# Adjacency loads moved to GpSimd, converted to bf16 in the transfer, in a two-layer graph attention kernel

## The chip, the cores and the metric

One core of one Trainium2 chip. The metric is the device time of one execution, in microseconds. Before the change: 1522.26 us, the median of 3 runs (1521.56 to 1523.56).

## The reference

Two layers of graph attention over the same graph of 8192 nodes with 64 features each. `adj` is an 8192 x 8192 matrix of int32 zeros and ones (256 MB), the same for both layers.

```python
def layer(x, adj, W, a, slope):            # layer 0: slope 0.2, layer 1: slope 0.01
    h = maximum(layernorm(x), 0)
    Wh = h @ W                             # 8192 x 64
    e = leaky_relu((Wh @ a1)[:, None] + (Wh @ a2)[None, :], slope)
    e = where(adj > 0, e, very_negative)
    return x + elu(softmax(e, axis=1) @ Wh)
```

## The kernel before, in words

The scores are a sum of a row term and a column term, so the exponential of the leaky ReLU is one of two products: a "steep" one where the sum is positive, a "shallow" one elsewhere. Which of the two holds is a sign, and whether the edge exists is a mask bit. For each row tile of 128 nodes the kernel builds two 0/1 matrices (edge and positive sum; edge and not positive) and multiplies each with prepared values on TensorE: `product(k, 0)` into `acc_steep`, `product(k, 1)` into `acc_shallow`, 64 matmuls of 128 x 130 columns each. There are 64 row tiles in each of the two layers.

A row tile of the adjacency, 128 x 8192, is worked in 8 chunks of 1024 columns. In layer 0 a chunk goes through these steps:

- SyncE (SP) loads it as int32, 512 KB, into one of 8 slots of `adj_in` (`load_adj`, L217 to L223), once the chunk that lay there has been compared (`mask_ready`).
- VectorE compares it with zero and writes an fp8 mask into one of 4 slots of `mask` (`masks`, L733 to L744).
- ScalarE writes the signs of the chunk's score sums as bf16 into one of 4 slots of `sign` (`signs`, L348 to L354).
- TensorE packs mask and signs into 16-bit words, with 16 tiny matmuls whose weights are the 128 x 128 blocks of mask and signs and whose moving operand is a column block of powers of two (`pack_chunk`, L510 to L528). The end of a chunk raises `chunk_packed`. One chunk is packed after every 16 matmuls of a product: during `product(k, 0)` chunks 4 to 7 of tile k+1, during `product(k, 1)` chunks 0 to 3 of tile k+2.
- VectorE and ScalarE read the words out of PSUM (L405 to L407, L787 to L792), VectorE splits them in two (L802 to L806) and unpacks them into the two fp8 matrices (`unpack`, L808 to L823, 8 operations each).

The packed mask words of all tiles stay in SBUF (`packed_adj`), so that layer 1 loads no adjacency and makes no masks.

The end of a row tile: ScalarE scales the two sums out of PSUM (L392, L393), VectorE adds and divides them (`epilogue`, L836 to L862), GpSimd and ScalarE compute the ELU and add the residual. GpSimd's part is `rows(k)`, L271 to L295, in program order: issue the load of the old rows `x_in` (L275), wait for VectorE's epilogue (`epi`, L278), minimum (L280, which releases ScalarE's `negative_exp`, L412) and maximum (L281), wait for `x_in` to have landed (L284), add (L286), wait for ScalarE's exponential and add it (L292, which releases VectorE's next epilogue through `out_ready`), issue the store (L295). A DMA issued by an engine is a step in that engine's program: GpSimd's are handled in its order between its operations, and all of GpSimd's use one queue; SP's use another.

The order on each engine is written out by hand: every engine has a `tile(k)` with its steps in a fixed order, in a hardware loop over k. ScalarE in its tile k makes the signs of tile k+1 (chunks 4 to 7) and of tile k+2 (chunks 0 to 3), and between them `scaled_sums` and `negative_exp(k-1)`. VectorE in its tile k runs masks of k+1 and k+2 in between unpacking, reading words and `epilogue(k-1)`.

Before the loop each layer has a serial start: layer norm of x in four parts (loaded by SP, L247), features on TensorE, maxima, exponential factors, thresholds (stored to DRAM and broadcast back, L259), values. In layer 1, `adj_in` and `mask` serve as scratch for it (`scratch`, `small`).

Of the kernel before, what the change touches and what calls it, by code (L numbers as in the profile page):

```python
# [25 lines left out]
P = 128  # L26
# [3 lines left out]
CHUNK = CHUNK_BLOCKS * P  # L30
ADJ_SLOTS = 8
MASK_SLOTS = 4
SIGN_SLOTS = 4
# [22 lines left out]
def two_layer_graph_attention(nc, x, adj, W0, a0, W1, a1, identity_in, powers_in, out):  # L56
# [19 lines left out]
    with ExitStack() as ctx:  # L76
# [48 lines left out]
        small = []  # L125
        for space in (packed[:, 0:TILES * TW // 2].bitcast(F32), mask[:].rearrange("p a b -> p (a b)").bitcast(F32)):
# [86 lines left out]
        def _(sp):  # L213
            sp.dma_start(identity[:], identity_in).then_inc(consts_in, 16)
            sp.dma_start(powers_f[:], powers_in).then_inc(consts_in, 16)

            def load_adj(k):  # L217
                for c in range(CHUNKS):

                    sp.wait_ge(mask_ready, CHUNKS * k + (c - ADJ_SLOTS + 1))  # L220
                    sp.dma_start(adj_in[:, c % ADJ_SLOTS, :],
                                 adj[bass.ds(k * P, P), c * CHUNK:(c + 1) * CHUNK]
                                 ).then_inc(adj_loaded[c % ADJ_SLOTS], 16)  # L223

            for l, (W, a, _) in enumerate(LAYERS):
                ts, hs = scratch[l]
                cols, sd, wT, dT = small[l]
                src = (x if l == 0 else x1).rearrange("(b p) f -> p b f", p=P)
                def load_params():
                    for q in range(2):  # L230
                        sp.dma_start(w_twice[q * F:(q + 1) * F, :], W).then_inc(params_in, 16)
                        sp.dma_start(wpair[q * F:(q + 1) * F, q, 0:F], W).then_inc(params_in, 16)
                    sp.dma_start(a_cols[:], a.rearrange("(t o) u -> o (t u)", t=2),
                                 allow_slow_non_contiguous=True).then_inc(params_in, 16)

                if l == 1:
# [11 lines left out]
                if l == 0:  # L248
                    for c in range(CHUNKS):
                        sp.dma_start(adj_in[:, c, :], adj[0:P, c * CHUNK:(c + 1) * CHUNK]).then_inc(adj_loaded[c], 16)  # L250
# [9 lines left out]
                if l == 0:  # L260
                    with sp.Fori(1, TILES) as k:
                        load_adj(k)


        @block.gpsimd
        def _(pool):
            for l in range(2):
                src = x if l == 0 else x1
# [187 lines left out]
        def _(pe):  # L456
            pe.wait_ge(consts_in, 32)
            for l in range(2):
# [50 lines left out]

                def pack_chunk(k, c):  # L510
                    n = l * TILES * CHUNKS + k * CHUNKS + c
# [34 lines left out]

                def chunks(k, c0, c1):
                    return [(k, c) for c in range(c0, c1)]

                H = HALF_CHUNKS  # L550

                def tile(k, narrow, next1=True, next2=True):
                    product(k, 0, narrow, chunks(k + 1, H, CHUNKS) if next1 else [])
                    product(k, 1, narrow, chunks(k + 2, 0, H) if next2 else [])

                def tiles(narrow):
                    product(0, 0, narrow, chunks(1, 0, CHUNKS))
                    product(0, 1, narrow, chunks(2, 0, H))
                    with pe.Fori(1, TILES - 2) as k:
                        tile(k, narrow)  # L560
                    tile(TILES - 2, narrow, next2=False)
                    tile(TILES - 1, narrow, next1=False, next2=False)

                for c in range(CHUNKS):
                    pack_chunk(0, c)
                pe.wait_ge(values_ready, l + 1)
# [10 lines left out]
        def _(dve):  # L577
# [42 lines left out]
            for l, (_, _, slope) in enumerate(LAYERS):  # L620
# [111 lines left out]
                nc.vector.tensor_copy(mean_wh[:], acc[1][:, 0:F])  # L732
                def masks(k, *chunks):  # L733
# [12 lines left out]
                masks(0, *range(HALF_CHUNKS))  # L746

# [116 lines left out]

                def tile(k, narrow, first=False, next1=True, next2=True):
                    H = HALF_CHUNKS
                    if not first:
                        shallow_sums(k - 1)
                    if next1:
                        masks(k + 1, H, H + 1)  # L870
                    unpack(k, 1)
                    if next1:
                        read_words(k + 1, 0)
                        masks(k + 1, H + 2)
                    if not first:
                        epilogue(k - 1, narrow)
                    if next1:
                        masks(k + 1, H + 3)
                    if next2:
                        masks(k + 2, 0, 1, 2)  # L880
                    if next1:
# [3 lines left out]
                    if next2:  # L885
                        masks(k + 2, 3)

                dve.wait_ge(thr_stored, 16 * (l + 1))
                dve.wait_ge(values_ready, l + 1)
                masks(0, *range(HALF_CHUNKS, CHUNKS))  # L890
                read_words(0, 0)
                masks(1, 0, 1, 2)
                read_words(0, 1)
                split_words(0)
                unpack(0, 0)
                masks(1, 3)

                def tiles(narrow):
                    tile(0, narrow, first=True)
                    with dve.Fori(1, TILES - 2) as k:  # L900
                        tile(k, narrow)
                    tile(TILES - 2, narrow, next2=False)
                    tile(TILES - 1, narrow, next1=False, next2=False)

# [40 lines left out]
```

## Time and profile before

| | |
|---|---|
| runs | 1522.26 us median, 1521.56 to 1523.56 (3 runs) |
| profiled execution: span | 1520.1 us |
| busy: TensorE, VectorE, ScalarE, GpSimd | 1340.8, 1301.2, 1271.4, 413.1 us |
| adjacency loads | 512 of 512 KB, issued by SP, median 5.0 us to landing |
| GpSimd's loads and stores of rows | 4 x 64 of 32 KB |

The profile is one execution. A row of the timeline gives the start and the length of an instruction or of a run of equal ones, both in us from the start of the span, and behind it, in brackets, how long the engine was idle before and what ended that. A row of the stretches gives the busy time of each engine in a stretch, the clock that TensorE was granted (1.00 is full), the mean busy share of the 16 DMA engines and what they moved. PE is TensorE's matmuls, PEld its weight loads, DVE is VectorE, ACT ScalarE, POOL GpSimd, SPq the transfers that SP issues. In the span the start of layer 0 takes up to about 84 us, layer 0's loop up to about 860 us, the start of layer 1 up to about 930 us, and the rest is layer 1's loop.

### The profile page before, as it was taken

To read this page: it belongs to the slowest core of one execution; us is meant where nothing else is said; L and a number is where in the kernel's file an instruction comes from. 1 tells how busy PE (TensorE), PEld (TensorE's weight loads), DVE (VectorE), ACT (ScalarE), POOL (GpSimd) and SP (SyncE) were. 2 spreads that over 40 slices of the span, in tenths; PEclk is the share of its full clock that TensorE was granted. 3 is DMA by queue.
4 is the path that set the end of the run, shared out by engine and by line. 5 is a ranking of instruction groups with operands and counts; after the bars stand their busy time and mean duration, and the time that the engine had idled before them with its cause. 6 is when DMAs were issued, how large, how long until landed. Compare 5 with 4: busy or idle time off the path is not lost.

```text
span 1520.1 us, 79027 instructions
## 1 busy us (share of the span) xinstructions
PE 1340.8 (88%) x28890; PEld 1311.3 (86%) x28890; DVE 1301.2 (86%) x4199; ACT 1271.4 (84%) x1765; POOL 413.1 (27%) x772
## 2 busy tenths in 40 slices
PE   3289999999999999999999646999999999999997
PEld 3179888888888888888888536999999999999997
DVE  7889999999999999999999986777777777777775
ACT  3578888788888888888888349999999999999994
POOL 0002333222233332222333200223332233323233
PEclk9589999999999999999999867999999999999999
DMA  6499999999999999999999220000000000000000
GB/s 170 167 335 356 354 349 353 346 351 356 351 352 349 350 351 346 356 351 353 351 349 347 66 112 4 7 7 7 7 8 8 7 7 7 8 8 7 7 7 10
DMA packets 100417, 290.16 MB, mean 191 GB/s; under 512 B 29984, under 2 KB 30240, under 8 KB 99872
## 3 DMA queue, kind: packets, MB, share of 16 engines
q1 hardware_dynamic: 92192, 281.32, 52.3%
q0 software_dynamic: 8192, 8.40, 1.6%
q8 instruction: 20, 0.33, 0.1%
q14 instruction: 13, 0.11, 0.0%
HBM read 285.41 MB, written 4.26 MB: 191 GB/s over the span
## 4 chain that ended last, share of the span: by engine, by line
PE 86%; issue 5%; DVE 4%; ACT 0%; POOL 0%; DVEq 0%; POOLq 0%; ACTq 0%
PE acc_steep L538 33%; PE acc_shallow L538 32%; PE pack L525 20%; PE feat L494 1%; DVE mask L597 0%; ACT sign L353 0%; DVE mask L607 0%; DVE adj_in L751 0%; DVE adj_in L715 0%; DVE adj_in L713 0%; DVE work L821 0%; DVE adj_in L617 0%; DVE adj_in L599 0%; PE turn L481 0%; DVE total L851 0%
## 5 line engine op out<-in xcount | busy, mean ns | idle before, releaser
L353 ACT ACTIVATE sign<-thresholds,s_row 128x1024 bf16<-128x1024 f32 x1024 | 1084.6, 1143 | 3.0 <-PE pack L525 3.0
L538 PE MATMUL acc_steep<-steep_values,work 128*128 128x130 f16 x8192 | 564.8, 220 | 13.4 <-DVE work L821 7.3
L538 PE MATMUL acc_shallow<-shallow_values,work 128*128 128x130 f16 x8192 | 559.0, 220 | 1.0 <-issue 1.0
L538 PEld LDWEIGHTS acc_steep<-steep_values,work 128*128 128x128 fp8e4 x8192 | 484.1, 97 | 17.4 <-issue 17.3
L538 PEld LDWEIGHTS acc_shallow<-shallow_values,work 128*128 128x128 fp8e4 x8192 | 480.7, 97 | 0.0
L525 PE MATMUL pack<-powers,sign 128*128 128x8 bf16 x8192 | 440.6, 166 | 13.2 <-ACT sign L353 8.9
L525 PEld LDWEIGHTS pack<-powers,sign 128*128 128x128 bf16 x8192 | 386.6, 96 | 13.9 <-issue 13.9
L743 DVE TENSOR_SCALAR mask<-adj_in 128x1024 fp8e4<-128x1024 int32 x512 | 339.8, 712 | 15.0 <-DVE e_mid L861 11.8
L525 PE MATMUL pack<-powers,mask 128*128 128x8 bf16 x4096 | 265.3, 166 | 68.3 <-issue 53.6
L280 POOL TENSOR_SCALAR e_mid<-e_mid 128x64 f32<-128x64 f32 x128 | 78.7, 615 | 904.8 <-DVE e_mid L861 904.8
L525 PEld LDWEIGHTS pack<-powers,mask 128*128 128x128 fp8e4 x4096 | 243.1, 96 | 88.6 <-issue 88.5
L821 DVE TENSOR_SCALAR work<-steep_words 128x512 uint16<-128x512 uint16 x1024 | 229.3, 293 | 0.0
L821 DVE TENSOR_SCALAR work<-shallow_words 128x512 uint16<-128x512 uint16 x1024 | 217.3, 284 | 0.2
L791 DVE TENSOR_SCALAR sign_words<-pack 128x256 uint16<-128x256 f32 x192 | 80.0, 417 | 28.7 <-PE pack L525 28.6
L392 ACT ACTIVATE sums<-acc_shallow,scale_c 128x65 f32<-128x65 f32 x64 | 20.2, 316 | 98.5 <-PE acc_shallow L538 98.5
L281 POOL TENSOR_SCALAR e_mid<-e_mid 128x64 f32<-128x64 f32 x128 | 99.0, 774 | 0.0
L832 DVE TENSOR_SCALAR sums<-acc_shallow,scale_c 128x65 f32<-128x65 f32 x64 | 18.4, 287 | 85.7 <-PE acc_shallow L538 85.7
L802 DVE TENSOR_TENSOR steep_words<-packed_adj,sign_words 128x512 uint16<-128x512 uint16 x128 | 54.6, 426 | 28.9 <-DVE sign_words L791 28.1
L851 DVE TENSOR_REDUCE total<-sums 128x65 f32<-128x260 f32 x128 | 76.9, 601 | 0.1
L292 POOL TENSOR_TENSOR x_out<-e_mid 128x64 f32<-128x64 f32 x128 | 58.8, 460 | 29.5 <-POOL e_mid L286 27.8
L286 POOL TENSOR_TENSOR e_mid<-e_mid,x_in 128x64 f32<-128x64 f32 x128 | 51.5, 402 | 30.8 <-POOL e_mid L281 28.8
L805 DVE TENSOR_TENSOR shallow_words<-packed_adj,steep_words 128x512 uint16<-128x512 uint16 x128 | 55.5, 433 | 4.4
(166 smaller groups left out, 782.1 us busy)
## 6 DMA issues: line engine op xcount, KB each, us to landing
adj_in<-in_adj SPq DMA_DIRECT2D x512, 512.0 KB, 5.0
thresholds<-threshold SPq DMA_DIRECT2D x4, 2048.0 KB, 9.4
x_in<-in_x POOLq DMA_DIRECT2D x64, 32.0 KB, 5.4
x_after_layer<-x_out POOLq DMA_DIRECT2D x64, 32.0 KB, 6.1
x_in<-x_after_layer POOLq DMA_DIRECT2D x64, 32.0 KB, 1.9
out_x<-x_out POOLq DMA_DIRECT2D x64, 32.0 KB, 1.8
packed_adj<-in_x SPq DMA_DIRECT2D x2, 512.0 KB, 5.4
adj_in<-x_after_layer SPq DMA_DIRECT2D x2, 512.0 KB, 5.8
```

What stands on the lines that cost most here:

```text
L280: nc.gpsimd.tensor_scalar(e_mid[:, 1, :], e_mid[:, 0, :], 0.0, None, ALU.min).then_inc(neg_ready, 1)
L281: nc.gpsimd.tensor_scalar(e_mid[:, 3, :], e_mid[:, 0, :], 0.0, -1.0, ALU.max, ALU.add).then_inc(elu_step, 1)
L292: nc.gpsimd.tensor_tensor(x_out[:], e_mid[:, 3, :], e_mid[:, 2, :], ALU.add).then_inc(out_ready, 1)
L353: nc.scalar.activation(sign[:, c % SIGN_SLOTS, :], thresholds[:, c * CHUNK:(c + 1) * CHUNK], ACT.Sign, bias=s_row[:, bass.ds(k, 1)]).then_ ...
L525: mm = pe.matmul(pack[half][:, kind, at * WORDS:(at + 1) * WORDS], tiles[:, c % slots, b * P:(b + 1) * P], powers[:], start=True, stop=True)
L538: mm = pe.matmul(acc[w][:, 0:values.shape[2] * C1], work[:, w, b, :], values[:, b, :, :].rearrange("p t c -> p (t c)"), start=(b == 0), st ...
L743: nc.vector.tensor_scalar(mask[:, c % MASK_SLOTS, :], adj_in[:, c % ADJ_SLOTS, :], 0.0, None, ALU.is_gt, saturate=False).then_inc(mask_rea ...
L791: nc.vector.tensor_scalar(sign_words[:, half * HW:(half + 1) * HW], pack[half][:, 1, :], float(2 ** BITS - 1), 0.5, ALU.add, ALU.mult).the ...
L802: nc.vector.tensor_tensor(steep_words[:], here, sign_words[:], ALU.bitwise_and).then_inc(split_step, 1)
L805: nc.vector.tensor_tensor(shallow_words[:], here, steep_words[:], ALU.bitwise_xor).then_inc(split_step, 1)
L821: ins = nc.vector.tensor_scalar(to[:, :, b * WORDS:(b + 1) * WORDS], words, shift, TWO_TWICE, op, ALU.bitwise_and)
L851: ins = nc.vector.tensor_reduce(total[:], sums[:, 0:parts, :].rearrange("p t c -> p c t"), AX.X, ALU.add)
```

## The change

GpSimd issues the adjacency loads instead of SP, into 16 bf16 slots (two row tiles, 32 KB a partition as before); the transfer converts int32 to bf16. VectorE compares with zero in place, bf16 to bf16, and TensorE reads the mask there; the fp8 `mask` and its 4 slots are gone, and layer 1's small scratch gets a place of its own (`late`). A slot is loaded again when TensorE has packed the chunk that lay there, two tiles earlier. The loops of the four engines step two tiles at a time, so that the slot's half (`side`) is a constant. Row tiles 0 and 1 are loaded from the first microsecond on, tile 2 as tile 0 is packed; then tile 3 ahead of `rows(0)`, and in the loop the loads of tile k+3 stand ahead of `rows(k)`.

```diff
-ADJ_SLOTS = 8
-MASK_SLOTS = 4
+ADJ_SLOTS = 16
...
-        adj_in = sb("adj_in", [P, ADJ_SLOTS, CHUNK], I32)
-        mask = sb("mask", [P, MASK_SLOTS, CHUNK], FP8)
+        adj_in = sb("adj_in", [P, ADJ_SLOTS, CHUNK], BF16)
+        late = sb("late", [P, 10 * BLOCKS + 2 * P], F32)
...
-            def load_adj(k):
-                for c in range(CHUNKS):
-
-                    sp.wait_ge(mask_ready, CHUNKS * k + (c - ADJ_SLOTS + 1))
-                    sp.dma_start(adj_in[:, c % ADJ_SLOTS, :],
-                                 adj[bass.ds(k * P, P), c * CHUNK:(c + 1) * CHUNK]
-                                 ).then_inc(adj_loaded[c % ADJ_SLOTS], 16)
...
-                    sp.wait_ge(mask_ready, CHUNKS * TILES - HALF_CHUNKS)
+                    sp.wait_ge(chunk_packed, CHUNKS * (TILES - 1))
...
         @block.gpsimd
         def _(pool):
+            def load_adj(k, side):
+                for c in range(CHUNKS):
+                    if isinstance(k, int) and k < 2:
+                        rows_of_k = slice(k * P, (k + 1) * P)
+                    else:
+                        pool.wait_ge(chunk_packed, CHUNKS * (k - 2) + c + 1)
+                        pool.nop(nofuse=True)
+                        rows_of_k = bass.ds(k * P, P)
+                    slot = CHUNKS * side + c
+                    pool.dma_start(adj_in[:, slot, :], adj[rows_of_k, c * CHUNK:(c + 1) * CHUNK]
+                                   ).then_inc(adj_loaded[slot], 16)
+
+            load_adj(0, 0)
+            load_adj(1, 1)
+            load_adj(2, 0)
...
-                rows(0, first=(l == 0))
-                with pool.Fori(1, TILES) as k:
+                if l == 1:
+                    rows(0)
+                    with pool.Fori(1, TILES) as k:
+                        rows(k)
+                    continue
+                load_adj(3, 1)
+                rows(0, first=True)
+                with pool.Fori(0, (TILES - 4) // 2) as j:
+                    load_adj(2 * j + 4, 0)
+                    rows(2 * j + 1)
+                    load_adj(2 * j + 5, 1)
+                    rows(2 * j + 2)
+                for k in range(TILES - 3, TILES):
                     rows(k)
...
-                        for kind, tiles, slots in ((0, mask, MASK_SLOTS), (1, sign, SIGN_SLOTS)):
+                        for kind, tiles, slot in ((0, adj_in, CHUNKS * side + c), (1, sign, c % SIGN_SLOTS)):
...
-                                           tiles[:, c % slots, b * P:(b + 1) * P], powers[:],
+                                           tiles[:, slot, b * P:(b + 1) * P], powers[:],
...
-                        n = k * CHUNKS + c
-                        loads = CHUNKS // ADJ_SLOTS * k + c // ADJ_SLOTS + 1
-                        dve.wait_ge(adj_loaded[c % ADJ_SLOTS], 16 * loads)
-                        if not (isinstance(k, int) and n < MASK_SLOTS):
-                            dve.wait_ge(chunk_packed, n - (MASK_SLOTS - 1))
+                        slot = CHUNKS * side + c
+                        dve.wait_ge(adj_loaded[slot], 8 * (k - side) + 16)
                         dve.nop(nofuse=True)
-                        nc.vector.tensor_scalar(mask[:, c % MASK_SLOTS, :], adj_in[:, c % ADJ_SLOTS, :], 0.0, None,
-                                                ALU.is_gt, saturate=False).then_inc(mask_ready, 1)
+                        nc.vector.tensor_scalar(adj_in[:, slot, :], adj_in[:, slot, :], 0.0, None,
+                                                ALU.is_gt).then_inc(mask_ready, 1)
```

## Rows read from the trace of the kernel before

**Rows 1.** By stretch: length, PE, PEld, DVE, ACT, POOL busy; clock, DMA share, GB/s.
```profile
200.00:400.00 200.00, 183.75 (x4227) 177.82 (x4225) 189.41 (x558) 165.97 (x248) 62.33 (x102) 1.00 0.98 351
...
2.00:10.00 8.00, 0.00 (x0) 0.00 (x0) 3.56 (x4) 1.16 (x2) 0.19 (x1) 1.00 1.17 210
20.00:26.00 6.00, 2.63 (x11) 2.26 (x12) 5.83 (x10) 1.17 (x6) 0.00 (x0) 1.00 1.02 411
58.00:60.00 2.00, 0.00 (x0) 0.00 (x0) 1.96 (x3) 1.00 (x2) 0.00 (x0) 0.50 1.05 451
...
104.00:108.00 4.00, 2.85 (x65) 2.54 (x63) 3.74 (x10) 4.00 (x8) 2.44 (x5) 1.00 0.91 303
```

**Rows 2.** Waits, 200 to 800 us: total, times, longest; last SP's queue.
```profile
POOL e_mid L280 <- DVE e_mid L861: 344.5, 50, 7.0
ACT sums L392 <- PE acc_shallow L538: 75.6, 49, 1.6
...
DVE mask L743 <- DVE e_mid L861: 9.7, 50, 0.2
...
SPq L221 <- DVE mask L743: 359.2, 148, 3.5
```

**Rows 3.** Timeline of DVE in one tile of layer 0.
```profile
698.08 2.75 DVE L743 TENSOR_SCALAR mask<-adj_in 128x1024 fp8e4<-128x1024 int32 x4 [0.19 <-DVE e_mid L861]
...
706.02 1.70 DVE L821 TENSOR_SCALAR work<-shallow_words 128x512 uint16<-128x512 uint16 x8
```

**Rows 4.** Timeline of PE in the same tile.
```profile
700.68 1.09 PE L538 MATMUL acc_shallow<-shallow_values,work 128*128 128x130 f16 x16
...
702.01 1.09 PE L538 MATMUL acc_shallow<-shallow_values,work 128*128 128x130 f16 x16
```

**Rows 5.** Timeline of GpSimd in layer 0: first row tile, one turn, row tile 60.
```profile
103.10 0.87 POOL L280 TENSOR_SCALAR e_mid<-e_mid 128x64 f32<-128x64 f32 x1 [100.91 <-DVE e_mid L861]
...
698.06 0.87 POOL L280 TENSOR_SCALAR e_mid<-e_mid 128x64 f32<-128x64 f32 x1 [7.00 <-DVE e_mid L861]
...
699.80 0.49 POOL L286 TENSOR_TENSOR e_mid<-e_mid,x_in 128x64 f32<-128x64 f32 x1 [0.23 <-POOL e_mid L281]
...
701.67 0.62 POOL L295 DMA_DIRECT2D x_after_layer<-x_out  x1 [0.65 <-POOL x_out L292]
702.65 0.55 POOL L275 DMA_DIRECT2D x_in<-in_x  x1 [0.36 <-issue]
...
831.62 0.87 POOL L280 TENSOR_SCALAR e_mid<-e_mid 128x64 f32<-128x64 f32 x1 [7.01 <-DVE e_mid L861]
```

**Rows 6.** Weight loads of the packing, 200 to 800 us.
```profile
L525 PEld LDWEIGHTS pack<-powers,mask 128*128 128x128 fp8e4 x3161 | 187.2, 95 | 58.7 <-issue 58.7
...
L525 PEld LDWEIGHTS pack<-powers,sign 128*128 128x128 bf16 x3161 | 176.6, 96 | 0.0
```

**Rows 7.** Landing of x_in: 200 to 800 us, then 1000 to 1400 us.
```profile
DMA to landing us min/median/max: 4.3/5.3/5.8
...
DMA to landing us min/median/max: 1.9/1.9/2.1
```

**Rows 8.** Timeline of GpSimd in layer 1, one turn.
```profile
1189.68 0.38 POOL L280 TENSOR_SCALAR e_mid<-e_mid 128x64 f32<-128x64 f32 x1 [4.85 <-DVE e_mid L861]
...
1190.70 0.32 POOL L286 TENSOR_TENSOR e_mid<-e_mid,x_in 128x64 f32<-128x64 f32 x1 [0.23 <-POOL e_mid L281]
...
1192.33 0.63 POOL L295 DMA_DIRECT2D out_x<-x_out  x1 [0.65 <-POOL x_out L292]
1193.39 0.55 POOL L275 DMA_DIRECT2D x_in<-x_after_layer  x1 [0.42 <-issue]
```

**Rows 9.** The two long issues of GpSimd.
```profile
789.36 3.99 POOL L295 DMA_DIRECT2D x_after_layer<-x_out  x1 [3.38 <-issue]
...
1385.87 1.53 POOL L295 DMA_DIRECT2D out_x<-x_out  x1 [3.37 <-issue]
```

**Rows 10.** The start: DVE's wait for x's third part.
```profile
12.16 1.75 DVE L597 TENSOR_REDUCE packed_adj<-packed_adj 128x24 f32<-128x1536 f32 x1 [0.50 <-DMA packed_adj<-in_x]
```

More of the change, by code:

```diff
@@ L125, in two_layer_graph_attention @@
         small = []
-        for space in (packed[:, 0:TILES * TW // 2].bitcast(F32), mask[:].rearrange("p a b -> p (a b)").bitcast(F32)):
+        for space in (packed[:, 0:TILES * TW // 2].bitcast(F32), late[:]):
             space = space[:, space.shape[1] - 10 * BLOCKS - 2 * P:]
@@ L247, in _ @@
                     sp.dma_start(ts[:, b0:b1, :], src[:, b0:b1, :]).then_inc(x_loaded[h], 16)
-                if l == 0:
-                    for c in range(CHUNKS):
-                        sp.dma_start(adj_in[:, c, :], adj[0:P, c * CHUNK:(c + 1) * CHUNK]).then_inc(adj_loaded[c], 16)
                 sp.wait_ge(dT_ready, l + 1)
@@ L508, in _, with pack_chunk @@
                 pe.matmul(acc[1][:, 0:F], mean_lhs[:], w_twice, start=True, stop=True).then_inc(mean_done, 1)
-                def pack_chunk(k, c):
+                def pack_chunk(k, c, side):
                     n = l * TILES * CHUNKS + k * CHUNKS + c
@@ L545, in product, with chunks, tile @@
                             pack_chunk(*packing[b // share])
-                def chunks(k, c0, c1):
-                    return [(k, c) for c in range(c0, c1)]
+                def chunks(k, c0, c1, side):
+                    return [(k, c, side) for c in range(c0, c1)]
                 H = HALF_CHUNKS
-                def tile(k, narrow, next1=True, next2=True):
-                    product(k, 0, narrow, chunks(k + 1, H, CHUNKS) if next1 else [])
-                    product(k, 1, narrow, chunks(k + 2, 0, H) if next2 else [])
+                def tile(k, side, narrow, next1=True, next2=True):
+                    product(k, 0, narrow, chunks(k + 1, H, CHUNKS, 1 - side) if next1 else [])
+                    product(k, 1, narrow, chunks(k + 2, 0, H, side) if next2 else [])
                 def tiles(narrow):
[L557 to L562, printed above, removed]
+                    product(0, 0, narrow, chunks(1, 0, CHUNKS, 1))
+                    product(0, 1, narrow, chunks(2, 0, H, 0))
+                    with pe.Fori(0, (TILES - 4) // 2) as j:
+                        tile(2 * j + 1, 1, narrow)
+                        tile(2 * j + 2, 0, narrow)
+                    tile(TILES - 3, 1, narrow)
+                    tile(TILES - 2, 0, narrow, next2=False)
+                    tile(TILES - 1, 1, narrow, next1=False, next2=False)
                 for c in range(CHUNKS):
-                    pack_chunk(0, c)
+                    pack_chunk(0, c, 0)
                 pe.wait_ge(values_ready, l + 1)
@@ L732, in _, with masks @@
                 nc.vector.tensor_copy(mean_wh[:], acc[1][:, 0:F])
-                def masks(k, *chunks):
+                def masks(k, side, *chunks):
                     if l == 1:
@@ L736, in masks @@
                     for c in chunks:
-                        n = k * CHUNKS + c
-                        loads = CHUNKS // ADJ_SLOTS * k + c // ADJ_SLOTS + 1
-                        dve.wait_ge(adj_loaded[c % ADJ_SLOTS], 16 * loads)
-                        if not (isinstance(k, int) and n < MASK_SLOTS):
-                            dve.wait_ge(chunk_packed, n - (MASK_SLOTS - 1))
+                        slot = CHUNKS * side + c
+                        dve.wait_ge(adj_loaded[slot], 8 * (k - side) + 16)
                         dve.nop(nofuse=True)
-                        nc.vector.tensor_scalar(mask[:, c % MASK_SLOTS, :], adj_in[:, c % ADJ_SLOTS, :], 0.0, None,
-                                                ALU.is_gt, saturate=False).then_inc(mask_ready, 1)
-                masks(0, *range(HALF_CHUNKS))
+                        nc.vector.tensor_scalar(adj_in[:, slot, :], adj_in[:, slot, :], 0.0, None,
+                                                ALU.is_gt).then_inc(mask_ready, 1)
+                masks(0, 0, *range(HALF_CHUNKS))
                 def cut_values(narrow):
@@ L862, in epilogue, with tile @@
                                                         ALU.mult, ALU.add))
-                def tile(k, narrow, first=False, next1=True, next2=True):
+                def tile(k, side, narrow, first=False, next1=True, next2=True):
                     H = HALF_CHUNKS
@@ L869, in tile @@
                     if next1:
-                        masks(k + 1, H, H + 1)
+                        masks(k + 1, 1 - side, H, H + 1)
                     unpack(k, 1)
@@ L873, in tile @@
                         read_words(k + 1, 0)
-                        masks(k + 1, H + 2)
+                        masks(k + 1, 1 - side, H + 2)
                     if not first:
@@ L877, in tile @@
                     if next1:
-                        masks(k + 1, H + 3)
+                        masks(k + 1, 1 - side, H + 3)
                     if next2:
-                        masks(k + 2, 0, 1, 2)
+                        masks(k + 2, side, 0, 1, 2)
                     if next1:
@@ L885, in tile @@
                     if next2:
-                        masks(k + 2, 3)
+                        masks(k + 2, side, 3)
                 dve.wait_ge(thr_stored, 16 * (l + 1))
                 dve.wait_ge(values_ready, l + 1)
-                masks(0, *range(HALF_CHUNKS, CHUNKS))
+                masks(0, 0, *range(HALF_CHUNKS, CHUNKS))
                 read_words(0, 0)
-                masks(1, 0, 1, 2)
+                masks(1, 1, 0, 1, 2)
                 read_words(0, 1)
@@ L895, in _ @@
                 unpack(0, 0)
-                masks(1, 3)
+                masks(1, 1, 3)
                 def tiles(narrow):
[L899 to L903, printed above, removed]
+                    tile(0, 0, narrow, first=True)
+                    with dve.Fori(0, (TILES - 4) // 2) as j:
+                        tile(2 * j + 1, 1, narrow)
+                        tile(2 * j + 2, 0, narrow)
+                    tile(TILES - 3, 1, narrow)
+                    tile(TILES - 2, 0, narrow, next2=False)
+                    tile(TILES - 1, 1, narrow, next1=False, next2=False)
                 with dve.If(is_narrow == 1):
```

3 lines of the change are left out of this document (removed).

## The prediction

> **What bounds the kernel now.** I read the busy times by stretch first, then the waits, then one tile on each engine, then the landing times of the transfers. Per stretch, layer 0 in its steady part keeps VectorE (DVE) busy 189.41 of 200 us, TensorE (PE) 183.75, ScalarE (ACT) 165.97, GpSimd (POOL) 62.33, and the DMA engines carry 351 GB/s at a share of 0.98 [rows 1]. Three candidates look full, so the waits decide: between 200 and 800 us DVE's waits are for its own earlier results (9.7 us in 50), none is for a load or for PE, while ACT waits for PE, SP's queue waits for DVE's masks, and POOL waits for DVE [rows 2]. The reader is to see that everyone else ends up behind DVE. One tile takes (831.62 − 103.10)/60 = 12.14 us, from GpSimd's row tile 0 to row tile 60 [rows 5]. So DVE is layer 0's bound.
>
> The DMA share of 0.98 does not mean that the engines can do no more: with eight adjacency loads queued, 20 to 26 us carries 411 GB/s, and the broadcast around 58 us carries 451 [rows 1]. Next behind DVE stands PE: a step of 16 matmuls and one packed chunk runs from 700.68 to 702.01, 1.33 us, so 8 steps need 10.7 us [rows 4]. ACT needs 12.14 x 165.97/200 = 10.1 us [rows 1]. Layer 1 has no adjacency loads and no masks; nothing of it is touched but the place of a small scratch, and I count it as unchanged.
>
> **The change, part by part.**
>
> *Masks on DVE.* Eight a tile. Now they follow each other every 2.75/4 = 0.69 us [rows 3]. A compare from bf16 to bf16 does not occur in the trace. The nearest row is the unpacking on 512 16-bit elements, one every 1.70/8 = 0.21 us [rows 3]; twice the elements gives at most 0.42, and 0.69 is the other end. I take 0.38: 8 x 0.31 = 2.5 us less a tile, DVE's need falls to about 9.7 us. Alone, this would leave PE's 10.7 as the bound and be worth 60 x (12.14 − 10.8) = 80 us.
>
> *PE reading bf16 instead of fp8.* Weight loads of the fp8 mask and of the bf16 signs take 95 and 96 ns [rows 6]: nothing.
>
> *SP's queue* loses 512 loads and their waits: nothing, no other transfer of layer 0's loop is on it.
>
> *The loads on GpSimd.* This is the step that sets the result. GpSimd runs one program in order: eight loads for row tile k+3, then the rows of tile k, which are: issue x_in, wait for DVE's epilogue, two small operations (L280, L281), wait for x_in, L286, L292, store (L295), and round again. Today x_in is issued some 7 us before it is needed, on an otherwise empty queue. After the change it is issued behind eight loads of 512 KB on the same queue, and GpSimd then sits in the wait before L286 until it has landed. The next eight loads are behind that wait, so they cannot overlap with it. The slots, 16 of them and a prefetch of two tiles, do not help: what counts is how often GpSimd gets round.
>
> One turn, from the first load's issue:
> - eight loads drain: the source is still int32, 8 x 0.524 MB = 4.19 MB, at the 411 GB/s of a full queue: 10.2 us. Issue is not slower: a store and the x_in after it start 702.65 − 701.67 = 0.98 us apart [rows 5], so 8 loads are issued in 7.8 us.
> - fixed time of issue and landing, once: 1.9 us, x_in's landing in layer 1 where nothing is in its way [rows 7].
> - L286 to the end of the store's issue: 699.80 to 702.29, 2.5 us in layer 0 and 1190.70 to 1192.96, 2.3 us in layer 1 [rows 5, 8]; I take 2.4.
> - to the next issue 0.36 us [rows 5].
>
> Sum 14.8 us against 12.14: 2.7 us more, and DVE's and PE's savings lie inside GpSimd's turn and are worth nothing. Who waits: ACT at its negative exponential (released by L280), DVE at its epilogue (released by L292), and the masks at their loads. 60 turns carry loads (tiles 4 to 63): 60 x 2.7 = +160 us. Bounds: at 451 GB/s the drain is 9.3 us, a turn 13.9 (+106); at the steady 351 GB/s it is 11.9, a turn 16.6 (+265). I stay with 411 because that row is the same rows of the same array with a full queue.
>
> That a small transfer waits behind loads shows already: x_in lands 5.3 us after its issue beside the adjacency loads, 1.9 without them [rows 7], and there the loads are on another queue. The Trainium skill, page "DMA: Bandwidth & Descriptors", section "Queues, rings and completion order", says that a completion count is written only after every earlier write of that DMA engine; by that rule x_in cannot be reported before the loads ahead of it, and the 5.3 us agree in kind.
>
> *TensorE's clock.* With some 10.7 busy us in 14.8, 72%, PE gets idle stretches of up to 4 us. Between 104 and 108 us it was busy 2.85 of 4 us, 71%, and kept a granted clock of 1.00 (2.4 GHz) [rows 1]. I count no loss; at 1.2 GHz throughout PE would need some 21 us a tile and set the pace itself, which is inside the range's upper end only in part.
>
> *Long issues.* GpSimd's issue stalls once per layer: 3.38 us of idle and a record of 3.99 at 789.36, 3.37 and 1.53 at 1385.87 [rows 9], where a store normally has 0.65 and 0.62 [rows 5]. So +6.1 and +3.6 us, after about 114 and another 112 transfers from GpSimd (two a tile). With ten a tile, layer 0 has 640: five or six such stalls, 5.7 x 6.1 = 35 us; since part of a stall lies over the drain I take half, +17 (ends 0 and 35).
>
> *Start.* Two row tiles of loads (8.4 MB) are now issued from the first microsecond, beside the first three parts of x, which DVE waits for until 12.16 us [rows 10]; today the adjacency follows x on SP's queue. Shared evenly, x's ten microseconds become twenty: +10. Ends: 0 (x goes first) and 20 (16 loads of 1.28 us go first). The masks of the start get cheaper by up to 11 x 0.3 us, of which I count 2. Net +8, ends −3 and +20. The start's loads are in long before the first mask.
>
> *Sum.* Profiled span 1520.1 us + 160 + 17 + 8 = 1705; the runs' median, 1522.26, lies 2.2 us above that span, so 1707 as a run's time. I say 1705.
>
> **Rivals.**
>
> *A, faster (5%).* GpSimd is hidden and PE sets the pace. The place is the wait before L286; the price is 60 x (10.8 − 12.14) = −80, with the start +8: about 1450. It decides from where GpSimd's turn gets under 12.14 us, which asks for a drain of 12.14 − 1.9 − 2.8 = 7.4 us, 567 GB/s, or for x_in to land past the loads. For it: all loads have two tiles of slack, and the record of a DMA issue is only 0.55 to 0.62 us [rows 5]. Against: no row reaches 567, and x_in is late even today. Exact balance, within 0.2%: 2%.
>
> *B, the drain goes by written bytes (8%).* Half the bytes are written; at 411 GB/s that is 5.1 us, less than the issue. Then the turn is 7.8 + 1.9 + 2.8 = 12.5 us: +22, 17 and 8, 1570. For it: the broadcast, which reads little and writes much, is the fastest row. Against: HBM must still deliver 4.19 MB in 7.8 us.
>
> *C, issue starves (12%).* DVE's 16-bit operations hold GpSimd up. L280 takes 0.87 us beside the masks [rows 5] and 0.38 in layer 1 [rows 8], 0.5 us more. With 0.5 on each issue: 9 x 1.48 + 1.9 + 2.8 = 18.0 us, +352: about 1895. Against: x_in's issue takes 0.55 us beside the unpacking (702.65) [rows 5] and 0.55 in layer 1 [rows 8]. The Trainium skill, page "SBUF — State Buffer", section "Who interferes with whom", states this rule (descriptor writing is locked out during DVE's two-port operations); it speaks against the change, and by the issue rows the trace does not bear it out.
>
> *D, converting slows the DMA engines (23%).* No transfer of the trace converts. At 350 GB/s the turn is 16.7 us, 1820; at the 210 GB/s of x's 256-byte rows [rows 1] it is 20 + 4.7 = 24.7, 2300. For it: a new path in each engine. Against: nothing in the trace.
>
> *The forecast* holds 50%, 1635 to 1810 by its own bounds.
>
> **How the numbers follow.** Below 1555 lie A and the balance, 7%. B, the forecast, C and half of D lie up to 1950; above it about 12%. So the range is 1555 to 1950. Changes under 0.2% could not be told from none with this kernel's runs. Faster 0.05, same 0.02, slower 0.93.
>
> **What would show it.** Right: in layer 0 GpSimd's longest wait is for x_in's landing before L286 (now it is for DVE's epilogue), x_in lands about 4 us or later after its issue, turns of 14 to 15 us, DMA busy some 10 us of each, DVE and PE idle 4 us a tile, masks near 0.38 us, layer 1 the same. Wrong: a turn near 11 us with GpSimd waiting for the epilogue (A); issue records over 1 us (C); the DMA busy throughout at under 350 GB/s of read data (D). A start that isn't longer would make the +8 wrong.

## The result and the profile after

The changed kernel takes 1825.07 us, the median of 4 runs (1820.07 to 1828.4), beside 1522.81 us (4 runs) for the kernel before: 1.198 times as long, 95% interval 1.1967 to 1.1998. The forecast was 1705 us in a range of 1555 to 1950: the time lies in the range and 120 us above the value. Its span is 1825.2 us, 305.1 more than before.

The page of the profile after: busy times, the 40 slices, the shares of the chain that ended last, and the DMA issues (KB each, median us to landing).

```profile
span 1825.2 us, 78328 instructions
...
PE 1461.8 (80%) x28890; PEld 1425.4 (78%) x28890; DVE 1169.5 (64%) x4199; ACT 1282.8 (70%) x1765; POOL 636.0 (35%) x1284
...
PEclk9778778888887888888788888669999999999999
DMA  7367767877877787787778778220000000000000
...
PE 36%; DMA 27%; issue 20%; POOL 4%; POOLq 4%; DVE 3%; ACT 0%; DVEq 0%; ACTq 0%
DMA x_in<-in_x 27%; PE acc_steep L549 15%; PE acc_shallow L549 14%; PE pack L536 6%; POOLq L261 2%; POOL adj_in L261 2%; POOL e_mid L286 1%; POOL x_out L292 1%; POOLq L257 1%; PE feat L505 0%; ACT sign L364 0%; DMA adj_in<-in_adj 0%; DVE work L831 0%; DVE late L620 0%; DVE adj_in L761 0%
...
adj_in<-in_adj POOLq DMA_DIRECT2D x512, 256.0 KB, 7.2
...
x_in<-in_x POOLq DMA_DIRECT2D x64, 32.0 KB, 8.6
```

Layer 0 now fills slices 3 to 25, with no engine full in it, and the DMA engines, busy throughout before, are at 0.6 to 0.8. x_in's transfer stands on the chain for 27% of the span, 493 us. The KB of a converting load are counted as written: 256, where 512 are read.

The waits of the profile after, 200 to 1100 us (total, times, longest); they answer to [rows 2]:

```profile
POOL e_mid L286 <- DMA x_in<-in_x: 385.7, 53, 8.5
DVE adj_in L753 <- DMA adj_in<-in_adj: 324.9, 160, 5.5
...
ACT e_mid L423 <- POOL e_mid L280: 189.7, 53, 6.4
...
POOL adj_in L261 <- PE pack L536: 16.6, 49, 2.5
```

Before, GpSimd waited 6.9 us a turn for DVE's epilogue and no row of that list had a wait for an adjacency load [rows 2]. Now GpSimd waits 7.3 us a turn for x_in, DVE waits for loads and ACT waits for GpSimd.

One turn of GpSimd after, with the first and the sixty-first turn's add (start, length, in brackets the idle time and what ended it); it answers to [rows 5]:

```profile
123.05 0.32 POOL L286 TENSOR_TENSOR e_mid<-e_mid,x_in 128x64 f32<-128x64 f32 x1 [0.17 <-POOL e_mid L281]
...
604.56 0.63 POOL L295 DMA_DIRECT2D x_after_layer<-x_out  x1 [0.68 <-POOL x_out L292]
605.56 0.54 POOL L261 DMA_DIRECT2D adj_in<-in_adj  x1 [0.37 <-issue]
606.24 0.53 POOL L261 DMA_DIRECT2D adj_in<-in_adj  x1 [0.15 <-issue]
...
610.39 0.53 POOL L261 DMA_DIRECT2D adj_in<-in_adj  x1 [0.16 <-issue]
611.12 0.54 POOL L275 DMA_DIRECT2D x_in<-in_x  x1 [0.20 <-issue]
611.69 0.39 POOL L280 TENSOR_SCALAR e_mid<-e_mid 128x64 f32<-128x64 f32 x1
612.04 0.43 POOL L281 TENSOR_SCALAR e_mid<-e_mid 128x64 f32<-128x64 f32 x1
620.20 0.46 POOL L286 TENSOR_TENSOR e_mid<-e_mid,x_in 128x64 f32<-128x64 f32 x1 [7.73 <-DMA x_in<-in_x]
...
622.63 0.54 POOL L261 DMA_DIRECT2D adj_in<-in_adj  x1
...
1142.95 0.32 POOL L286 TENSOR_TENSOR e_mid<-e_mid,x_in 128x64 f32<-128x64 f32 x1 [7.83 <-DMA x_in<-in_x]
```

From the first load's issue to x_in's arrival: 620.20 − 605.56 = 14.64 us (14.4 at the median of row tiles 10 to 57). From there to the next turn's first load 2.43. The mean turn is (1142.95 − 123.05)/60 = 17.00 us against 12.14 before. L280 (611.69) no longer waits for the epilogue, which was done long before.

The stretches after (columns as in [rows 1]):

```profile
500.00:700.00 200.00, 158.48 (x3050) 153.49 (x3047) 110.62 (x397) 122.23 (x179) 84.25 (x168) 0.82 0.75 127
602.00:606.00 4.00, 4.00 (x64) 4.00 (x62) 2.94 (x13) 4.00 (x5) 1.87 (x4) 0.50 0.03 9
...
1400.00:1600.00 200.00, 200.00 (x4232) 200.00 (x4229) 153.90 (x616) 197.53 (x243) 63.32 (x132) 1.00 0.02 7
...
613.00:614.00 1.00, 0.00 (x0) 0.00 (x0) 0.30 (x1) 1.00 (x2) 0.00 (x0) 1.00 1.06 182
618.00:624.00 6.00, 5.82 (x90) 5.76 (x91) 4.54 (x18) 5.21 (x7) 2.49 (x5) 0.50 0.19 33
```

Between 602 and 606 us, while GpSimd finishes the rows, the DMA engines are at 0.03: they have nothing. DVE is busy 110.62/200 x 17.0 = 9.4 us a turn, and idle for the rest. Layer 1 is what it was.

The start after, DVE's reductions of the first three parts of x; it answers to [rows 10]:

```profile
14.50 1.22 DVE L610 TENSOR_REDUCE packed_adj<-packed_adj 128x16 f32<-128x1024 f32 x1 [13.13 <-DMA packed_adj<-in_x]
...
29.57 1.22 DVE L610 TENSOR_REDUCE packed_adj<-packed_adj 128x16 f32<-128x1024 f32 x1 [12.39 <-DMA packed_adj<-in_x]
...
32.86 1.75 DVE L610 TENSOR_REDUCE packed_adj<-packed_adj 128x24 f32<-128x1536 f32 x1 [0.59 <-DMA packed_adj<-in_x]
```

The third part is reduced at 32.86 us, 20.7 later than before, and the first row tile comes out 123.05 − 104.78 = 18.3 us later. The whole difference: 60 x 4.856 = 291.3 in the turns, 18.3 in the start, −4.5 behind row tile 60; the sum is 305.1.

### The profile page after: what moved, and what is told of

The parts are those of the page before. It is cut to its first block, busy times and chain, and to the rows that moved or that the text cites. A ratio compares the mean times of both kernels' runs of the same rounds, so it can differ in the third digit from the quotient of the medians.

```text
span 1825.2 us, 78328 instructions
## 1 busy us (share of the span) xinstructions
PE 1461.8 (80%) x28890; PEld 1425.4 (78%) x28890; DVE 1169.5 (64%) x4199; ACT 1282.8 (70%) x1765; POOL 636.0 (35%) x1284
## 4 chain that ended last, share of the span: by engine, by line
PE 36%; DMA 27%; issue 20%; POOL 4%; POOLq 4%; DVE 3%; ACT 0%; DVEq 0%; ACTq 0%
DMA x_in<-in_x 27%; PE acc_steep L549 15%; PE acc_shallow L549 14%; PE pack L536 6%; POOLq L261 2%; POOL adj_in L261 2%; POOL e_mid L286 1%; POOL x_out L292 1%; POOLq L257 1%; PE feat L505 0%; ACT sign L364 0%; DMA adj_in<-in_adj 0%; DVE work L831 0%; DVE late L620 0%; DVE adj_in L761 0%
## 5 line engine op out<-in xcount | busy, mean ns | idle before, releaser
L549 PE MATMUL acc_steep<-steep_values,work 128*128 128x130 f16 x8192 | 657.9, 242 | 12.6 <-DVE work L831 6.8
L549 PEld LDWEIGHTS acc_steep<-steep_values,work 128*128 128x128 fp8e4 x8192 | 568.4, 109 | 14.5 <-issue 14.4
L536 PE MATMUL pack<-powers,adj_in 128*128 128x8 bf16 x4096 | 273.7, 168 | 231.9 <-issue 152.0
L536 PEld LDWEIGHTS pack<-powers,adj_in 128*128 128x128 bf16 x4096 | 253.1, 100 | 260.1 <-issue 259.3
L753 DVE TENSOR_SCALAR adj_in<-adj_in 128x1024 bf16<-128x1024 bf16 x512 | 207.2, 428 | 370.9 <-DMA adj_in<-in_adj 362.4
L261 POOL DMA_DIRECT2D adj_in<-in_adj x512 | 275.1, 540 | 183.0 <-PE pack L536 110.2
L423 ACT ACTIVATE e_mid<-e_mid 128x64 f32<-128x64 f32 x128 | 32.7, 255 | 219.1 <-POOL e_mid L280 218.9
L280 POOL TENSOR_SCALAR e_mid<-e_mid 128x64 f32<-128x64 f32 x128 | 50.2, 392 | 390.3 <-DVE e_mid L871 388.6
L416 ACT CAST packed_adj<-pack 128x256 f32 (+1 forms) x64 | 23.8, 372 | 112.5 <-PE pack L536 112.5
L403 ACT ACTIVATE sums<-acc_steep,scale_a 128x65 f32<-128x65 f32 x128 | 40.2, 314 | 73.3 <-PE acc_steep L549 66.5
L842 DVE TENSOR_SCALAR sums<-acc_shallow,scale_c 128x65 f32<-128x65 f32 x64 | 18.3, 286 | 84.9 <-PE acc_shallow L549 84.9
```

Of the source, the lines that this page charges most:

```text
L261: pool.dma_start(adj_in[:, slot, :], adj[rows_of_k, c * CHUNK:(c + 1) * CHUNK]).then_inc(adj_loaded[slot], 16)
L280: nc.gpsimd.tensor_scalar(e_mid[:, 1, :], e_mid[:, 0, :], 0.0, None, ALU.min).then_inc(neg_ready, 1)
L403: nc.scalar.activation(sums[:, at, :], acc[w][:, 0:C1], ACT.Copy, scale=high[:, bass.ds(k, 1)])
L549: mm = pe.matmul(acc[w][:, 0:values.shape[2] * C1], work[:, w, b, :], values[:, b, :, :].rearrange("p t c -> p (t c)"), start=(b == 0), st ...
L753: nc.vector.tensor_scalar(adj_in[:, slot, :], adj_in[:, slot, :], 0.0, None, ALU.is_gt).then_inc(mask_ready, 1)
```

## The experiments

**1. x_in ahead of the loads.** GpSimd issues the next tile's x_in right after its store, and then the eight loads; nothing else moves.

```diff
+                    if ahead and not last:
+                        load_x(k + 1)      # behind the store of rows(k)
```

> In layer 0 GpSimd issues x_in for the next row tile right after the store, ahead of the eight loads and not behind them; nothing else differs from the changed kernel. Theory (GpSimd sits in the wait for x_in, which lies in one queue behind 4 MB of loads, and the next loads stand behind that wait): x_in lands some 2 us after its issue, the 7.3 us of waiting before L286 go, the loads follow each other without a pause, and a turn falls from 17.0 us to what the drain, GpSimd's own work or TensorE need, 11 to 12.8 us: 1825 - 60 x (17.0 - 11.9) = about 1520 us (1465 to 1575). Rival 1 (the conversion makes the DMA engines slow, and the drain alone is the bound): a turn of 14.5 us or more with x_in landing early, 1675 us or more. Rival 2 (GpSimd's issue is starved by VectorE): the turn stays near 17 and issue records are over 1 us.

Measured: 1509.27 us, ratio 0.9923 (0.9903 to 0.9944) to the kernel before; the turn is 11.55 us. The stretch from 200 to 400 us, and the first wait of 200 to 800 us:

```profile
200.00:400.00 200.00, 191.16 (x4422) 189.07 (x4420) 163.78 (x584) 173.01 (x259) 133.00 (x242) 0.97 1.05 185
```
```profile
DVE adj_in L760 <- DMA adj_in<-in_adj: 65.8, 74, 2.3
```

The same loads, converted and issued by the same engine, and the kernel is 0.8% faster than before the change: the 300 us hung on the order. GpSimd no longer stands in x_in's wait for all that was queued ahead of it, and the DMA engines stay at 1.05. x_in lands 4.1 us after its issue, where I had expected some 2. The masks still wait for loads, 1.3 us a turn.

**2. x_in on SP's queue.** It is asked for at the same point of GpSimd's program, but SP issues it.

```diff
-                    pool.dma_start(x_in[:], src[bass.ds(k * P, P), :]).then_inc(x_in_loaded, 16)
+                    pool.nop(nofuse=True).then_inc(x_in_go, 1)      # layer 0; SP issues it
```

> x_in of layer 0 is issued by SP, on SP's own queue, at the very point where GpSimd issued it (GpSimd signals after its eight loads); order and moment are those of the changed kernel, the queue alone differs. If x_in is late because it is in the same queue behind the loads: it lands some 4 to 5 us after its issue (5.3 us was what it took beside loads on another queue in the kernel before), and a turn is 17.0 - 4 = 13 us, about 1585 us. If it is late because the DMA engines are full, whatever the queue: it lands after 8.6 us as in the changed kernel, 1825 us.

Measured: 1826.22 us, ratio 1.1974 (1.1933 to 1.2015); the turn is 16.85 us. GpSimd's wait for x_in, x_in's landing, and the add behind that wait (count, then min/median/max in ns), all from 200 to 800 us:

```profile
POOL e_mid L295 <- DMA x_in<-in_x: 195.2, 36, 6.6
```
```profile
DMA to landing us min/median/max: 5.5/6.6/7.9
```
```profile
L295 POOL TENSOR_TENSOR e_mid<-e_mid,x_in x36: 318/2894/3507, 202.4 to 796.9; 128x64 f32<-128x64 f32 x36
```

The time is that of the second case, the landing lies between the two: two differences cancel in the time. x_in lands 6.6 us after SP's issue, where it took 8.7 in the changed kernel in the same stretch, and GpSimd waits 195.2/36 = 5.4 us a turn for it and not 7.3. What this gains goes into the add, which takes 2.9 us in place of 0.45: in the turn at 610 us it runs from 610.45 to 613.03, beside DVE's masks (from 609.82) and unpacking (610.82 to 612.52), which are nearly over when the changed kernel's add begins. With the short add the turn would be some 14.5 us, by my estimate: 16.85 − 2.4. So some 2 us of x_in's delay hang on the queue, and most of it does not: 6.6 us are still far from the 1.9 of [rows 7].

The Trainium skill, page "DMA: Bandwidth & Descriptors", section "Queues, rings and completion order", has two rules here: each DMA engine takes turns between the queues it has work for, and a completion count lands only after every earlier write of that engine, across its queues. The first lets x_in overtake a load of the other queue, and in this turn it does: the last of the eight loads is issued at 603.07 and lands 9.5 us later, while x_in, issued by SP at 603.31, lands after 7.0 us. That the second holds x_in back is not shown: until 606.9 us no packet of SP's queue moves at all, 143 of 144 follow by 609.9, and x_in lands at 610.3. Why the first packet comes over 3.5 us after the issue stays open.

**3. Loads after x.** GpSimd waits for x's last part ahead of its first adjacency load.

```diff
+            pool.wait_ge(x_loaded[LAST - 1], 16)
             load_adj(0, 0)
```

> The changed kernel, but GpSimd waits for the third part of x before its first load. Theory (the start's 18 us are x's 256-byte rows losing against the loads): the first row tile is reached 18 us earlier (103 us and not 121.7), turns stay at 17.0 us: 1807 us. Rival (the late start is hidden behind GpSimd's turns, or the loads come too late for the first masks): no gain, 1825 us.

Measured: 1791.08 us, ratio 1.1745 (1.1714 to 1.1777). DVE reduces the third part at 12.08 us, as before the change, and the first row tile's add is at 102.33, 20.7 us earlier. The turn is 16.80. So of the 34 us, 21 are the start and about 12 the turns (60 x 0.2; why they are shorter no run shows). The loads had pushed x's parts back, and they had bought nothing: they are not needed before the first masks.

**4. The transfers alone.** A kernel without the layers: turns of eight loads of one row tile and x_in behind them, the next turn when all have landed; on SP's queue as int32, on GpSimd's as int32, converting, with 2 KB rows unconverted, with x_in first, and converting beside DVE's 16-bit operations.

```diff
+            for c in range(8):
+                eng.dma_start(to[:, c, :], src[rows, c * cols:c * cols + CHUNK]).then_inc(loaded[c], 16)
+            eng.dma_start(x_in[:], x[rows, :]).then_inc(x_loaded, 16)
+            # then wait for all nine
```

> The transfers alone, no layer is computed and the output is a copy of x: turns of eight loads of 128 x 1024 with an x_in of 32 KB behind them, each turn waiting for x_in, six turns of each kind. SP without conversion; GpSimd without conversion; GpSimd converting int32 to bf16; GpSimd with 2 KB rows without conversion (half of the bytes read); GpSimd converting with x_in ahead of the loads; GpSimd converting beside back-to-back 16-bit operations on VectorE. If the conversion costs the DMA engines nothing and written bytes do not count: first issue to x_in's landing near 12 us in the first three kinds (4.19 MB at 411 GB/s and 1.9 us), 7 us in the fourth. If the conversion slows the engines: 14 us or more in the third kind and 12 in the second. If the software queue does: 14 us in the second already. If VectorE starves the issue: records over 0.9 us and 14 us or more in the last kind alone.

Measured in one execution, by the timeline of the issues. Each row starts with the first load of a turn, so a pair of rows spans one turn: SP's int32, GpSimd's int32, converting (the second of the pair begins the next kind), 2 KB rows. The last row is one of converting beside DVE. The length in a row marked x8 is that of the eight issues:

```profile
51.82 3.80 SPq L46 DMA_DIRECT2D whole<-in_adj  x8
...
64.45 3.71 SPq L46 DMA_DIRECT2D whole<-in_adj  x8
...
89.30 4.33 POOL L46 DMA_DIRECT2D whole<-in_adj  x8 [88.85 <-SPq L14]
...
102.67 4.17 POOL L46 DMA_DIRECT2D whole<-in_adj  x8 [8.51 <-DMA x_in<-in_x]
...
239.94 4.24 POOL L46 DMA_DIRECT2D half<-in_adj  x8 [9.52 <-DMA x_in<-in_x]
...
254.43 1.07 POOL L46 DMA_DIRECT2D half<-in_adj  x2 [9.70 <-DMA x_in<-in_x]
...
264.55 4.23 POOL L46 DMA_DIRECT2D half<-in_adj  x8 [3.22 <-DMA x_in<-in_x]
274.29 4.24 POOL L46 DMA_DIRECT2D half<-in_adj  x8 [4.99 <-DMA x_in<-in_x]
...
410.26 5.26 POOL L46 DMA_DIRECT2D half<-in_adj  x8 [7.40 <-DMA x_in<-in_x]
```

The medians, from first load to first load, are 12.6 us (SP, int32), 13.4 (GpSimd, int32), 14.3 (converting; 13.0 to 14.5), 9.5 (2 KB rows) and 14.6 (converting beside DVE). Counted to the last landing, as the 14.64 us above nearly is, they are 12.6, 13.05, 13.9 (12.6 to 14.1), 9.1 and 14.2, and with x_in ahead of the converting loads 13.0. Converting writes the same bytes as the 2 KB rows and takes 4.8 us more, and it is near the 13.05 us of GpSimd's loads that read as much without converting: the written bytes do not set the drain. Against my 12.1 us, SP's int32 burst is 0.5 longer, GpSimd's queue adds 0.45 and converting 0.9. That the 0.9 is the conversion's is not shown: two of its six turns took 12.6 and 12.7 us, and the same loads behind x_in 13.0. Beside DVE eight issues take 4.5 to 5.3 us in five turns, and one stalled by 2.15 us besides, in place of 4.2: issuing is slowed a little, not starved.

**5. Both moves together**, of 1 and 3.

> x_in issued ahead of the loads, and the first loads only after the third part of x: the two edits together. If both gains are independent (turns of 11.55 us in place of 17.0, a start 20 us shorter): 1509 - 20 = 1489 us (1480 to 1500), faster than the kernel before by some 2%. If the start is made up for later anyway: 1509.

Measured: 1484.54 us, ratio 0.9762 (0.9731 to 0.9793); first tile 102.91, turn 11.515 us. The two losses add up as expected.

**6. Half the rows.** As the changed kernel, but each load reads 2 KB a row without conversion, so half of the adjacency is left out.

```diff
-                    pool.dma_start(adj_in[:, slot, :], adj[rows_of_k, c * CHUNK:(c + 1) * CHUNK]
+                    pool.dma_start(adj_in[:, slot, :], adj.bitcast(BF16)[rows_of_k, 2 * c * CHUNK:(2 * c + 1) * CHUNK]
```

> The changed kernel with one edit: each load takes 1024 bf16 elements (2 KB of a row) without conversion, so half of the adjacency's bytes are never read and the mask is not the reference's; written bytes, issues and order stay. The transfers alone took 9.4 us a turn in this form and 14.3 converting. Theory (a turn is drain plus GpSimd's tail, added and not overlapped): 17.0 - 4.9 = 12.1 us a turn, 1825 - 60 x 4.9 = about 1531 us. Rival (the turn is set by something else, TensorE at half clock or ScalarE's wait for GpSimd): a turn of 14 us or more, over 1640 us.

Measured: 1621.24 us, ratio 1.0673 (1.0632 to 1.0715); the turn is 13.59 us. This missed. GpSimd's add by lines, 200 to 800 us, and the timelines of GpSimd and DVE around one of them:

```profile
L286 POOL TENSOR_TENSOR e_mid<-e_mid,x_in 128x64 f32<-128x64 f32 x44 | 79.4, 1805 | 104.1 <-DMA x_in<-in_x 104.1
```
```profile
561.07 0.54 POOL L261 DMA_DIRECT2D adj_in<-in_adj  x1
...
570.44 2.73 POOL L286 TENSOR_TENSOR e_mid<-e_mid,x_in 128x64 f32<-128x64 f32 x1 [2.19 <-DMA x_in<-in_x]
...
575.32 0.54 POOL L261 DMA_DIRECT2D adj_in<-in_adj  x1 [0.38 <-PE pack L536]
```
```profile
569.95 1.09 DVE L753 TENSOR_SCALAR adj_in<-adj_in 128x1024 bf16<-128x1024 bf16 x3
570.95 1.70 DVE L831 TENSOR_SCALAR work<-shallow_words 128x512 uint16<-128x512 uint16 x8
```

The drain is as in experiment 4: 570.44 − 561.07 = 9.37 us. What I had left out is the tail: the add takes 1.8 us on average, where it takes 0.45 in the changed kernel, as it now falls on DVE's masks and unpacking, as in experiment 2. 9.4 + 2.5 + 1.4 = 13.3, against 13.6 measured. With the smaller drain GpSimd's serial turn stays the limit; the drain alone does not bring the kernel back.

**7. x_in first and half the rows**, experiments 1 and 6 together (half of the adjacency left out).

> x_in ahead of the loads, and loads of 2 KB of a row without conversion (half of the adjacency is not read, the mask is not the reference's). It asks what bounds x_in_first at 11.55 us a turn. If the drain of 4.19 MB does: a turn falls to TensorE's 10.7 to 10.9 us, 1509 - 60 x 0.75 = about 1464 us. If GpSimd's own program or the waits between engines do: 11.4 us or more, 1500 us or more.

Measured: 1458.34 us, ratio 0.9577 (0.9563 to 0.9591); the turn is 10.93 us. So of experiment 1's 11.55 us, 0.6 were still the drain; what is left is close to the 10.7 us that TensorE needs [rows 4].

**8. Loads ahead of the wait.** x_in stays behind the loads before it, but the next eight loads are issued between the maximum and the wait for x_in.

```diff
                     pool.wait_ge(elu_step, 2 * n + 1)
+                    between()                        # load_adj(k + 4, side)
                     pool.wait_ge(x_in_loaded, 16 * (n + 1))
```

> x_in stays behind eight loads as in the changed kernel, but GpSimd issues the next eight loads (tile k+4) between L281 and the wait for x_in, so that they no longer stand behind that wait. Theory (the harm is that the loads stand behind the wait, which empties the DMA engines for some 5 us a turn): the engines stay filled, x_in still lands 8 us or more after its issue, and a turn falls to 11.6 to 12.3 us, about 1510 to 1550 us. Rival (x_in being late is itself the harm, through ScalarE's and VectorE's waits for GpSimd): a turn stays above 15 us, 1700 us or more.

Measured: 1464.6 us, ratio 0.962 (0.9606 to 0.9634); the turn is 10.84 us, lower than expected. Stretch and first two waits (200 to 400 us; 200 to 800 us):

```profile
200.00:400.00 200.00, 199.50 (x4744) 198.64 (x4742) 180.00 (x630) 184.13 (x279) 141.41 (x262) 1.00 1.10 200
```
```profile
POOL e_mid L280 <- DVE e_mid L871: 66.5, 52, 4.3
ACT sums L403 <- PE acc_shallow L549: 51.1, 55, 3.5
```

TensorE is full, at a granted clock of 1.00, and GpSimd waits for the epilogue again. x_in still lands late, 6.3 us at the median, and it costs nothing: the loads behind it are out. They also move more than in experiment 1, 200 GB/s of written data in place of 185; that is the same bytes in a shorter turn. I put the shorter turn down to the place of the loads, before the tail of the rows and not behind it, which no run tests by itself. With the engines never dry, 4.19 MB are read within TensorE's 10.84 us (387 GB/s), and no landing is added.

**9. The same with the loads after x.** Experiment 8 and the line of experiment 3.

> This kernel is loads_before_wait with one line more: GpSimd waits for the last load of the start's packed x and s before it issues its first adjacency load. Theory (the two losses of the change are separate: the turns, lost to loads that stand behind GpSimd's wait for x_in, and the start, lost to 256 KB loads that share the DMA engines with the start's own loads): the first row tile comes out at 102 to 107 us in place of 126.9, as in loads_after_x (102.3, from 123.0), the turn stays at 10.8 us since TensorE bounds it, so 1461.9 - 20 to 24 us, 1438 to 1446. Rival (the early loads pay for themselves: later ones make the first masks late, and the first four tiles wait for their loads): the turns of the first four tiles stretch by 3 to 5 us each and the time stays at 1455 to 1465.

Measured: 1442.63 us (5 runs, 1440.58 to 1444.3), ratio 0.9478 (0.9465 to 0.949). GpSimd's minimum of row tiles 0 and 60, and a stretch:

```profile
102.50 0.84 POOL L281 TENSOR_SCALAR e_mid<-e_mid 128x64 f32<-128x64 f32 x1 [7.83 <-DVE e_mid L872]
...
750.68 0.85 POOL L281 TENSOR_SCALAR e_mid<-e_mid 128x64 f32<-128x64 f32 x1 [1.49 <-DVE e_mid L872]
```
```profile
500.00:700.00 200.00, 199.45 (x4745) 198.74 (x4743) 180.48 (x629) 184.19 (x279) 140.66 (x263) 1.00 1.10 200
```

The turn is (750.68 − 102.50)/60 = 10.80 us and the start is that of the kernel before. This is faster than both kernels, by 5.2% than the one before the change.

## Why the prediction was right, and where its sizes were off

**The mechanism held.** I had put the loss in GpSimd's one program: eight loads, x_in, a wait for it, and the next eight loads behind that wait. Experiment 8 moves only those loads past the wait and takes 360 us away. DVE's and PE's savings came to nothing, as said: with the order mended they appear, and TensorE's 10.7 us from [rows 4] is the 10.8 us turn of experiments 8 and 9.

**The drain and its landing were mis-sized.** 10.2 + 1.9 = 12.1 us stood for what measured 14.64 in the turn shown, and the turn of 17.00 lies outside the bounds that I gave it, 13.9 to 16.6; 60 turns are +291 where I had +160. The rate of a full queue [rows 1] plus the landing of one small transfer [rows 7] is not the time of a burst that begins and ends on empty engines. SP's own int32 burst already takes 12.6 us to the last landing. GpSimd's queue and converting, which I had priced at nothing, add 0.45 and 0.9 at the medians of experiment 4 (the 0.9 not shown to be the conversion's), and 0.5 more comes in the whole kernel; of this 0.5 no run shows the cause.

**The tail was right.** 2.4 + 0.36 us was forecast; 2.43 to the next load in one turn shown above, and 605.56 − 602.92 = 2.64 in the other.

**The queue was only a part of x_in's delay.** I had written that x_in stands behind the loads "on the same queue". On a queue of its own (experiment 2) it lands 6.6 us after its issue in place of 8.7, so some 2 us were the queue's; the rest stays, and [rows 7], where x_in was already late on a queue of its own, had said so. The time did not show it, since the add took up the 2 us.

**Long issues: too many.** I had +17 us. The trace after shows three in layer 0, of 2.3 to 3.0 us of idle time, which are within the measured turns.

**The start: +8 forecast, +18.3 measured,** near the end of 20 in which the loads go first. Experiment 3 gives 20.7 back.

**Masks and weight loads were right.** Three masks in a row take 1.09 us (the rows of experiment 6), 0.36 each, where 0.38 was taken; DVE's 9.4 us a turn stand against 9.7. Weight loads of the bf16 mask take 100 ns and of the signs 98 over the execution.

**TensorE's clock: the premise was wrong, the result not.** I had expected 1.00. Its mean is 0.82 between 500 and 700 us; the engine is empty at 613 to 614 and granted 0.50, 1.2 GHz, from 618 to 624. That costs little here because PE is off the path: GpSimd waits for its packing 16.6 us in 49 waits.

**The rivals.** A (PE sets the pace, about 1450) did not happen, but its price was right, as experiments 8 and 9 show; what it asks for is loads that overlap the wait, not 567 GB/s. B (written bytes) falls with experiment 4. C (issue starved) falls for the issues: they come every 0.69 us in the changed kernel. Its cause seems to show on GpSimd's arithmetic, the add of 1.8 us in experiment 6 and of 2.9 in experiment 2. The rule I had cited for C (the Trainium skill, "SBUF — State Buffer", "Who interferes with whom") agrees with that add, and hardly with the issues. D (converting slows the engines) gives the nearest number by its milder end, 1820, but by luck: at most some 0.9 us of the 2.5 that the drain took beyond 12.1 are the conversion.

**The sum mended:** 1520.1 + 291.3 + 18.3 − 4.5 = 1825.2. Against the forecast, the turns were 131 us too cheap and the start 10; the 17 us of long issues and the 4.5 behind row tile 60 went the other way. That leaves the 120 us.

## What to carry to other kernels

A DMA wait on an engine that also issues the loads is a barrier for these loads: count how often the engine gets round, not how many slots there are, and put the loads ahead of the wait. Price a burst that starts and ends on empty engines by such a burst, and a stream that never runs dry by its rate. Where loads are moved to the first microsecond, ask which transfers of the start they now stand beside.

## What the runs showed of the hardware

- A 32 KB load on an otherwise unused queue lands 6.6 us after its issue beside eight 512 KB loads, and 8.7 behind them on their queue, where 1.9 us is its time alone. On the queue of its own it overtakes the last of the loads issued ahead of it.
- A converting load is not priced by what it writes: a row tile takes 14.3 us, 13.4 unconverted on the same queue, and 9.5 with the same bytes written and half read. The GB/s of the page of the profile count what is written.
- Loads of x (256-byte rows) issued beside sixteen loads of 512 KB (4 KB rows) come late: DVE has the second part at 29.57 us in place of 8.98, and at 8.85 when the loads wait for x. That the short rows are the reason was not tried.
- GpSimd's add of 128x64 takes 1.8 us (experiment 6) or 2.9 (experiment 2) instead of 0.45 where it falls on DVE's bf16 masks and 16-bit unpacking. That these cause it was read from the timelines and not tried by itself.
- TensorE's granted clock fell to 0.50 in the two turns of the changed kernel shown here, once behind a stretch (613 to 614 us) in which the engine was empty; in the loop of experiment 8, where the engine is kept full, it is 1.00.
